# Scatters of a batch issued apart, and a shorter Newton chain, in a pre-norm attention and mixture-of-experts block

## The chip, the cores and the metric

One Trainium2 (trn2) chip, one core. The metric is the device time of one execution in microseconds. The kernel before was run three times: 590.86 us in the median, 589.6 to 592.45.

## What is computed

The input is `x` of 16 batches x 256 tokens x 128 features, in f32. The block is

- `x = x + attention(layernorm(x))`, with 16 heads of 8 features. The score is the covariance of centred q and k plus a product of their variances, then softmax over the keys, times v, times Wo.
- `x = x + moe(layernorm(x))`, with 8 experts of 512 hidden units and a shared expert. Each token goes to the two experts with the largest logits.

The change touches the second layer norm and the sending of its rows:

```
m, v = mean(x2), var(x2)                 # over the 128 features of a token
x2n  = (x2 - m) / sqrt(v + 1e-5)
logits = x2n @ Wg ; two largest -> experts of the token
xrows[slot(token, k)] = x2n[token]       # k = 0, 1: sorted by expert, in HBM
```

## The kernel before

The kernel has two phases: attention over 16 batches, with the second norm and the routing of each batch behind it, and then the experts, in tiles of 256 sorted rows.

**The batch loop.** Every engine runs the same loop of turns `i` from -2 to 19, each written out in steps `u` = 0 to 7. Turns -2 to 5 and 14 to 19 are written out, turns 6 to 13 run in a hardware loop with two turns a round (`run`, L262). A turn works on several batches at once: the first norm of batch `i+2` (L385, L629), its q and k (L635), the scores and maxima of batch `i` (L688, L941: 8 steps, two halves `q` of 128 tokens each, so 16 maxima a turn, each adding 1 to `max_r`), the exponentials and the product with v of batches `i-1` and `i-2` (L701, L498, L713), the residual of batch `i-2` (L796), the second norm of batch `i-3` (L395, L602, L609), and the sending of the rows of batch `i-4` (L422). The order on each engine is fixed by the program; semaphores tie the engines together.

**The second norm.** VectorE makes mean and variance (L806, L812) and, as a first guess of 1/sqrt, an integer y0 (L826, semaphore `y0_r`). GpSimd (POOL) makes three Newton steps of it for both halves at once (L399 to L403, tiles of 128 x 2), then `-mean*y` (L404, L405), 14 instructions of which each waits for the one before (class `Chain`). Then it writes the normalised rows twice, once for each expert of the token, into `xrow` (L410, `xrow_r`), and keeps a copy of x2 in `xs` (L413, `x2keep`). TensorE transposes the rows in step 4 (L602), ScalarE copies them out (L490), TensorE makes the logits in step 5 (L609), VectorE copies them (L843) and finds the two largest.

**POOL's order in a turn** (L443): first norm of batch `i+2` (L392, L393), rows of batch `i-3`, then `scatter` of batch `i-4`: copies of the logits and the largest values (L425, L426), and four indirect DMAs, one after the other (L433; two halves by two experts, 128 rows of 129 words each), then the copy of the transposed rows (`keep_columns`, L420, `xkeep`).

**What waits for POOL**: TensorE's L602 for `xrow_r` and L629 (step 3) for `xn_r`; VectorE's residual (L795, step 7) for `x2keep`; ScalarE's L490 for `xkeep` of the batch before; a tile of `xrow` is written again only when the scatters of two batches before have landed (`scat`, L408, L829).

**The experts** (L976): SP loads tiles of rows from `xrows`, TensorE multiplies (L1075 to L1085, 16 matmuls of L1085 a tile), POOL sends the results with indirect DMAs (L1293), two a tile. TensorE's clock and VectorE's work there are not touched by the change.

Of the kernel before, what the change touches and what calls it, by code (L numbers as in the profile page):

```python
# [29 lines left out]
ALU = mybir.AluOpType  # L30
# [3 lines left out]
P = 128  # L34
# [3 lines left out]
QT = S // P  # L38
# [3 lines left out]
UNITS = H // 2  # L42
# [4 lines left out]
TOPK = 2  # L47
# [8 lines left out]
XROWS = DUMMY + TT  # L56
# [56 lines left out]
def wait_apart(eng, passed, *waits):  # L113


    for sem, value in waits:
        wait(eng, sem, value)
        eng.sem_inc(passed, 1)
# [28 lines left out]
def block_kernel(nc, x, Wq, Wk, Wv, Wo, Wg, W1, b1, W2, b2, Ws1, bs1, Ws2, bs2, consts, out):  # L147
    ctx = ExitStack()
    with ctx:
        def sb(name, shape, dt=F32):  # L150
            return ctx.enter_context(nc.sbuf_tensor(name, shape, dt))
# [7 lines left out]
        xrows = nc.dram_tensor("xrows", [XROWS, XW], F32, kind="Internal").ap()  # L159
# [48 lines left out]
        onT = sb("onT", [P, S])  # L208
        x2 = sb("x2", [P, QT, E])
        st2, mv2 = sb("st2", [P, QT, 6]), sb("mv2", [P, QT, 2])  # L210
        ve2, y2, t2, nmr2 = sb("ve2", [P, QT]), sb("y2", [P, QT]), sb("t2", [P, QT]), sb("nmr2", [P, QT])
        xrow = [sb(f"xrow{i}", [P, QT, TOPK, XW]) for i in range(2)]
        idrun = sb("idrun", [P, QT * TOPK])
        x2nT = sb("x2nT", [P, S])
# [9 lines left out]
        slot = [sb(f"slot{i}", [P, QT * TOPK], I32) for i in range(2)]  # L224
# [23 lines left out]
        def has(i, lag):  # L248

            return 0 <= i - lag < B if isinstance(i, int) else True  # L250
# [5 lines left out]
        def pv_at(i, u):  # L256

            k = (u - 3) % UNITS
            b, lag = (i - 1, 1) if u >= 3 else (i - 2, 2)
            return b, (k // 2 if k % 2 else None), lag  # L260

        def run(eng, iteration, before=None):  # L262

# [20 lines left out]
        with nc.Block() as block:  # L284
# [82 lines left out]
            def _(pool):  # L367
# [26 lines left out]

                def rows_of_tokens(b, par):  # L395

                    pool.wait_ge(s["y0_r"], b + 1)
                    c = Chain(pool, s["n2c"], 14, b, s["passed"])
                    for _ in range(3):  # L399
                        c(nc.gpsimd.tensor_tensor(t2[:, :], y2[:, :], y2[:, :], ALU.mult))  # L400
                        c(nc.gpsimd.tensor_tensor(t2[:, :], t2[:, :], ve2[:, :], ALU.mult))
                        c(nc.gpsimd.tensor_scalar(t2[:, :], t2[:, :], -0.5, 1.5, ALU.mult, ALU.add))  # L402
                        c(nc.gpsimd.tensor_tensor(y2[:, :], y2[:, :], t2[:, :], ALU.mult))  # L403
                    c(nc.gpsimd.tensor_tensor(t2[:, :], mv2[:, :, 0], y2[:, :], ALU.mult))  # L404
                    c(nc.gpsimd.tensor_scalar(nmr2[:, :], t2[:, :], -1.0, 0.0, ALU.mult, ALU.add))  # L405
                    c.done()

                    wait_apart(pool, s["passed"], (s["scat"], 16 * QT * TOPK * (b - 1)))  # L408
                    for q in range(QT):
                        last = nc.gpsimd.tensor_scalar(xrow[par][:, q, :, 0:E], x2[:, q, :].unsqueeze(1).to_broadcast([P, TOPK, E]),  # L410
                                                       y2[:, q:q + 1], nmr2[:, q:q + 1], ALU.mult, ALU.add)
                    last.then_inc(s["xrow_r"], 1)
                    nc.gpsimd.tensor_copy(xs[:, bass.ds(QT * b, QT), :], x2[:, :, :]).then_inc(s["x2keep"], 1)  # L413

                def keep_columns(b):
# [3 lines left out]
                        pool.wait_ge(s["split_r"], 2 * (NE + 1))  # L419
                    nc.gpsimd.tensor_copy(x2nT_all[:, bass.ds(S * b, S)], x2nT[:, :]).then_inc(s["xkeep"], 1)  # L420

                def scatter(b, par):  # L422

                    pool.wait_ge(s["v8_r"], b + 1)
                    nc.gpsimd.tensor_copy(logits[:, bass.ds(QT * b, QT), :], lg[:, :, :])  # L425
                    nc.gpsimd.tensor_copy(top8[:, bass.ds(QT * b, QT), :], v8[:, :, :]).then_inc(s["keep_r"], 1)  # L426

                    wait_apart(pool, s["passed"], (s["slot_r"], b + 1), (s["id_r"], b + 1), (s["xrow_r"], b + 1),
                               (s["scat"], 16 * QT * TOPK * b))
                    for q in range(QT):  # L430
                        for k in range(TOPK):
                            n = q * TOPK + k
                            nc.gpsimd.indirect_dma_start(out=xrows, out_offset=bass.IndirectOffsetOnAxis(ap=slot[par][:, n:n + 1], axis=0),  # L433
                                                         in_=xrow[par][:, q, k, :], in_offset=None,
                                                         bounds_check=XROWS - 1, oob_is_err=False).then_inc(s["scat"], 16)

                def split_w1(e):
                    c = Chain(pool, s["split_r"], 2, e)
# [4 lines left out]
                def iteration(i, par):  # L443
                    nxt = 1 - par
                    if has(i, -2):
                        layer_norm_in(i + 2, par)
                    if has(i, 3):
                        rows_of_tokens(i - 3, nxt)
                    if has(i, 4):
                        scatter(i - 4, par)  # L450
                    if has(i, 3):
                        keep_columns(i - 3)
                    if isinstance(i, int) and 0 <= i <= 2:
                        if i == 0:
                            pool.wait_ge(s["w1_in"], 32)
                        for e in range(3 * i, 3 * (i + 1)):
                            split_w1(e)
# [865 lines left out]
```

## Time and profile before

| | |
|---|---|
| runs shown | 590.86 us median of 3 (589.6 to 592.45) |
| profiled execution | span 630.4 us from first to last instruction; no time of its own is listed beside it |
| TensorE (PE) busy | 510.3 us, 81% of the span |
| VectorE (DVE) busy | 389.0 us, 62% |
| ScalarE (ACT) busy | 323.9 us, 51% |
| GpSimd (POOL) busy | 271.6 us, 43% |
| mean granted TensorE clock | 0.948 of full speed |

Times in the trace are microseconds from the start of the span. A line of the timeline has the start, the duration, engine, line and operation, what is written and read, the count where several were merged, and in brackets the idle time of the engine before it with what ended it ("remote" stands for something that the profile does not know). A line of the windows has the stretch, its length, the busy time of each engine with its instructions in brackets, the granted TensorE clock as a share of full speed, the busy share of the DMA engines, and GB/s.

### The profile page before, as it was taken

What the parts mean: (1) busy time and instruction counts of PE and PEld (TensorE: products, weight loads), DVE (VectorE), ACT (ScalarE), POOL (GpSimd) and SP (SyncE); (2) the same over time, 40 slices, a digit from 0 to 9 for tenths busy, and PEclk for the clock granted to TensorE, in tenths of its full rate; (3) what the DMA queues carried; (4) which work ended last, traced back from release to release, by engine and by line L of the source; (5) the groups of instructions that cost most, each with busy time, mean ns of one, the idle gap of its engine ahead of it and who ended that gap; (6) DMA issues with size and microseconds to landing.
All of it is one profiled execution on the core that took longest, in us unless ns stands there. A gap on an engine that the chain in (4) does not pass through costs nothing.

```text
span 630.4 us, 14740 instructions
## 1 busy us (share of the span) xinstructions
PE 510.3 (81%) x4172; PEld 357.2 (57%) x4208; DVE 389.0 (62%) x1261; ACT 323.9 (51%) x731; POOL 271.6 (43%) x528
## 2 busy tenths in 40 slices
PE   3568989888788789878788878898899999999810
PEld 2223545545445445445444444898799988888710
DVE  4567678767657657766757755357465555555327
ACT  2215777666556556556556666443244444444414
POOL 4356122563254253354244345444035655556520
PEclk9988999999899899899889999898899999999975
DMA  8262333322211111211221100002302222222039
GB/s 241 67 200 57 88 97 88 98 57 55 58 55 50 55 53 50 57 56 50 65 74 38 43 20 18 18 6 82 86 26 79 67 65 74 63 72 71 25 118 283
DMA packets 67916, 46.08 MB, mean 73 GB/s; under 512 B 8867, under 2 KB 63499, under 8 KB 67868
## 3 DMA queue, kind: packets, MB, share of 16 engines
q1 hardware_dynamic: 63260, 37.06, 20.9%
q0 software_dynamic: 4608, 8.44, 4.1%
q8 instruction: 23, 0.38, 0.3%
q14 instruction: 25, 0.20, 0.1%
HBM read 25.32 MB, written 20.92 MB: 73 GB/s over the span
## 4 chain that ended last, share of the span: by engine, by line
PE 36%; issue 26%; POOL 14%; DVE 10%; DMA 5%; SPq 3%; another core or an unknown queue 2%; POOLq 2%; ACT 1%; DVEq 0%; ACTq 0%
PE ps L1085 17%; DVE negmax L941 3%; POOL xrows L433 3%; PE ps L1075 3%; PE ps L1077 3%; PE ps L1076 3%; PE ps L713 2%; PE ps L688 2%; DMA ka<-dk 2%; PE ps L701 2%; POOL t L400 1%; POOL y L403 1%; DMA xs<-L_attn_x 1%; POOL t L402 1%
## 5 line engine op out<-in xcount | busy, mean ns | idle before, releaser
L941 DVE TENSOR_REDUCE negmax<-ps 128x2 f32<-128x512 f32 x256 | 171.4, 680 | 95.4 <-PE ps L688 66.7
L498 ACT ACTIVATE probs<-ps 128x512 f32<-128x512 f32 x256 | 139.0, 594 | 65.1 <-PE ps L701 52.1
L688 PE MATMUL ps<-ka,qa 128*128 128x512 bf16 x220 | 79.7, 403 | 39.5 <-DVE negmax L941 25.1
L701 PE MATMUL ps<-qa,ka 128*128 128x256 bf16 x512 | 81.4, 276 | 10.6 <-DMA qa<-mT 6.6
L713 PE MATMUL ps<-probs,vx 128*32 128x256 f32 x1024 | 75.1, 410 | 0.0
L433 POOL DMA_INDIRECT xrows<-xrow,slot x64 | 63.6, 994 | 20.7 <-issue 20.7
L400 POOL TENSOR_TENSOR t<-y 128x2 f32<-128x2 f32 x48 | 9.7, 202 | 144.8 <-DVE y L826 139.1
L701 PEld LDWEIGHTS ps<-qa,ka 128*128 128x128 bf16 x512 | 45.0, 100 | 37.9 <-ACT probs L498 17.1
L1293 POOL DMA_INDIRECT orows<-vx,probs x40 | 41.9, 1047 | 56.4 <-DVE vx L1231 43.9
L688 PEld LDWEIGHTS ps<-ka,qa 128*128 128x128 bf16 x256 | 24.2, 100 | 70.8 <-DVE negmax L941 49.1
L1293 POOL DMA_INDIRECT orows<-vx,ka x40 | 41.4, 1036 | 30.0 <-DVE vx L1231 17.0
L713 PEld LDWEIGHTS ps<-probs,vx 128*32 128x32 f32 x1024 | 30.6, 114 | 22.0 <-issue 13.6
L513 ACT ACTIVATE oT<-ps 128x256 f32<-128x256 f32 x64 | 24.2, 378 | 28.1 <-PE ps L713 17.4
L1134 ACT ACTIVATE fill<-ps,probs 128x256 f32<-128x256 f32 x40 | 15.7, 474 | 31.5 <-PE ps L1085 28.1
L1134 ACT ACTIVATE fill<-ps,ka 128x256 f32<-128x256 f32 x40 | 15.7, 474 | 27.4 <-PE ps L1085 27.4
L582 PE MATMUL ps<-cst,oT 128*128 128x128 f32 x128 | 24.9, 277 | 1.7 <-DVE on L788 1.1
L1231 DVE TENSOR_TENSOR vx<-ps,ka 128x256 f32<-128x256 f32 x20 | 8.5, 423 | 27.9 <-PE ps L1085 20.9
L392 POOL TENSOR_TENSOR xn<-xs,y 128x256 f32<-128x256 f32 (+1 forms) x16 | 10.0, 625 | 33.4 <-DVE nmr L767 17.2
L1075 PE MATMUL ps<-xT,probs 128*128 128x256 bf16 x80 | 22.4, 280 | 2.4 <-DVE xT L1163 2.4
L1231 DVE TENSOR_TENSOR vx<-ps,probs 128x256 f32<-128x256 f32 x20 | 8.5, 424 | 23.6 <-PE ps L1085 23.6
L1085 PE MATMUL ps<-ka,hid 128*128 128x128 f32 x160 | 20.1, 279 | 3.3 <-DVE vx L1231 3.3
L1077 PE MATMUL ps<-xT,probs 128*128 128x256 bf16 x80 | 22.4, 280 | 0.0
(206 smaller groups left out, 1161.4 us busy)
## 6 DMA issues: line engine op xcount, KB each, us to landing
qa<-dq SPq DMA_DIRECT2D x32, 128.0 KB, 2.1
ka<-dk SPq DMA_DIRECT2D x128, 32.0 KB, 1.9
probs<-xrows SPq DMA_DIRECT2D x20, 129.0 KB, 2.1
ka<-xrows SPq DMA_DIRECT2D x20, 129.0 KB, 2.2
dq<-qk_parts SPq DMA_DIRECT2D x16, 128.0 KB, 2.3
dk<-qk_parts SPq DMA_DIRECT2D x16, 128.0 KB, 2.4
w1f<-L_ffn_W SPq DMA_DIRECT2D x1, 2048.0 KB, 8.9
records<-L_ffn_W SPq DMA_DIRECT2D x8, 256.0 KB, 3.1
```

Of the source, the lines that this page charges most:

```text
L433: nc.gpsimd.indirect_dma_start(out=xrows, out_offset=bass.IndirectOffsetOnAxis(ap=slot[par][:, n:n + 1], axis=0), in_=xrow[par][:, q, k, : ...
L498: nc.scalar.activation(probs[g % 2][:, 2 * (k % 2) + a, :, :].rearrange("p q t -> p (q t)"), ps_st[a], ACT.Exp).then_inc(s["exp_r"], 1)
L582: last = nc.tensor.transpose(bank[:, q * P:(q + 1) * P], oT[:, g, q * P:(q + 1) * P], con("ident"))
L688: nc.tensor.matmul(ps_s1[q][:, :, :], qa[par][:, g, q * P:(q + 1) * P], ka[par][:, g, j:j + 2, :], start=True, stop=True).then_inc(s["s1_p ...
L701: last = nc.tensor.matmul(ps_st[a][:, q * S:(q + 1) * S], ka[bp][:, g, j, q * P:(q + 1) * P], qa[bp][:, g, :], start=True, stop=True)
L713: last = nc.tensor.matmul(ps_pv[ROWS * j:ROWS * (j + 1), 0:S], vx[bp][:, q, HG * g + j, :], probs[g % 2][:, j, q, :], start=q == 0, stop=q ...
L941: nc.vector.tensor_reduce(negmax[:, q, 2 * u:2 * u + 2], ps_s1[q], AX.X, ALU.max, negate=True).then_inc(s["max_r"], 1)
L1075: nc.tensor.matmul(ps_h[m % 2][:, f, :], high[:, at], xT[m][:, 0, :], start=True, stop=False)
L1077: last = nc.tensor.matmul(ps_h[m % 2][:, f, :], low[:, at], xT[m][:, 0, :], start=False, stop=True)
L1085: last = nc.tensor.matmul(ps_y[:, q, :], hid[m % 2][:, f, q * P:(q + 1) * P], w[:, REC_W2 + f * E:REC_W2 + (f + 1) * E], start=f == 0, sto ...
L1134: last = nc.scalar.activation(hid[m % 2][:, f, :], ps_h[m % 2][:, f, :], ACT.Silu, bias=w[:, REC_B1 + f:REC_B1 + f + 1])
L1293: nc.gpsimd.indirect_dma_start(out=orows, out_offset=bass.IndirectOffsetOnAxis(ap=xg[j][:, q, E:XW].bitcast(I32), axis=0), in_=yb[j][:, q, ...
```

## The change

The Newton chain works on each half's single column with instructions that take two per-partition scalars: `t = y*y*h` and `y = (t + 1.5)*y`, where `h = -0.5*(v + eps)` is made once. Of each pair of instructions (one for each half) only the second is waited for, so 7 steps are counted in place of 14. The rows are `(x2 - mean)*y`, so that `nmr2` is gone.

The four scatters of a batch are four calls, and while there are maxima in the turn (turns up to 15) each waits for the first maximum of its own step: 2, 4, 5 and 7. Between them lie the copy of x2 (after the second) and the copy of the columns (after the third); the copies of logits and largest values come first, ahead of the Newton chain.

```diff
@@ tiles @@
-        ve2, y2, t2, nmr2 = sb("ve2", [P, QT]), sb("y2", [P, QT]), sb("t2", [P, QT]), sb("nmr2", [P, QT])
+        ve2, y2, t2, h2 = sb("ve2", [P, QT]), sb("y2", [P, QT]), sb("t2", [P, QT]), sb("h2", [P, QT])
+        SCATTER_AT = (2, 4, 5, 7)
@@ rows_of_tokens @@
-                    pool.wait_ge(s["y0_r"], b + 1)
-                    c = Chain(pool, s["n2c"], 14, b, s["passed"])
+                    wait_apart(pool, s["passed"], (s["y0_r"], b + 1))
+                    c = Chain(pool, s["n2c"], 7, b, s["passed"])
+                    c(nc.gpsimd.tensor_scalar(h2[:, :], ve2[:, :], -0.5, 0.0, ALU.mult, ALU.add))
                     for _ in range(3):
-                        c(nc.gpsimd.tensor_tensor(t2[:, :], y2[:, :], y2[:, :], ALU.mult))
-                        c(nc.gpsimd.tensor_tensor(t2[:, :], t2[:, :], ve2[:, :], ALU.mult))
-                        c(nc.gpsimd.tensor_scalar(t2[:, :], t2[:, :], -0.5, 1.5, ALU.mult, ALU.add))
-                        c(nc.gpsimd.tensor_tensor(y2[:, :], y2[:, :], t2[:, :], ALU.mult))
-                    c(nc.gpsimd.tensor_tensor(t2[:, :], mv2[:, :, 0], y2[:, :], ALU.mult))
-                    c(nc.gpsimd.tensor_scalar(nmr2[:, :], t2[:, :], -1.0, 0.0, ALU.mult, ALU.add))
+                        for q in range(QT):
+                            y = y2[:, q:q + 1]
+                            last = nc.gpsimd.tensor_scalar(t2[:, q:q + 1], y, y, h2[:, q:q + 1], ALU.mult, ALU.mult)
+                        c(last)
+                        for q in range(QT):
+                            y = y2[:, q:q + 1]
+                            last = nc.gpsimd.tensor_scalar(y, t2[:, q:q + 1], 1.5, y, ALU.add, ALU.mult)
+                        c(last)
                     c.done()
...
-                                                       y2[:, q:q + 1], nmr2[:, q:q + 1], ALU.mult, ALU.add)
+                                                       mv2[:, q, 0:1], y2[:, q:q + 1], ALU.subtract, ALU.mult)
                     last.then_inc(s["xrow_r"], 1)
+                def keep_tokens(b):
                     nc.gpsimd.tensor_copy(xs[:, bass.ds(QT * b, QT), :], x2[:, :, :]).then_inc(s["x2keep"], 1)
...
-                def scatter(b, par):
+                def keep_gates(b):
                     pool.wait_ge(s["v8_r"], b + 1)
                     nc.gpsimd.tensor_copy(logits[:, bass.ds(QT * b, QT), :], lg[:, :, :])
                     nc.gpsimd.tensor_copy(top8[:, bass.ds(QT * b, QT), :], v8[:, :, :]).then_inc(s["keep_r"], 1)
...
+                def scatter(i, par, n):
+                    b, (q, k) = i - 4, divmod(n, TOPK)
+                    if n == 0:
+                        wait_apart(pool, s["passed"], (s["slot_r"], b + 1), (s["id_r"], b + 1), (s["xrow_r"], b + 1),
+                                   (s["scat"], 16 * QT * TOPK * b))
+                    if has(i, 0):
+                        wait_apart(pool, s["passed"], (s["max_r"], QT * (UNITS * i + SCATTER_AT[n]) + 1))
+                    nc.gpsimd.indirect_dma_start(...).then_inc(s["scat"], 16)
...
@@ iteration @@
+                    if has(i, 4):
+                        keep_gates(i - 4)
                     if has(i, 3):
                         rows_of_tokens(i - 3, nxt)
-                    if has(i, 4):
-                        scatter(i - 4, par)
-                    if has(i, 3):
-                        keep_columns(i - 3)
+                    for n in range(QT * TOPK):
+                        if has(i, 4):
+                            scatter(i, par, n)
+                        if n == 1 and has(i, 3):
+                            keep_tokens(i - 3)
+                        if n == 2 and has(i, 3):
+                            keep_columns(i - 3)
```

## Rows read from the trace of the kernel before

**Rows 1.** The page's first line.
```profile
span 630.4 us, 14740 instructions
```
**Rows 2.** The windows: turn 3, turn 5, turns 6 to 13, turn 11.
```profile
85.35:104.67 19.32, 17.14 (x155) 10.28 (x155) 14.81 (x50) 13.28 (x29) 5.74 (x20) 1.00 0.25 72
...
124.57:145.22 20.65, 18.07 (x159) 10.46 (x161) 15.32 (x54) 13.71 (x30) 9.99 (x26) 1.00 0.29 80
145.22:332.49 187.27, 154.41 (x1254) 89.06 (x1273) 122.62 (x432) 109.51 (x233) 78.74 (x206) 0.94 0.20 56
...
263.04:285.43 22.39, 18.28 (x164) 10.84 (x166) 15.32 (x56) 13.96 (x30) 9.99 (x26) 1.00 0.19 53
```
**Rows 3.** The waits: who waited for whom, total, times, longest.
```profile
PE ps L602 <- POOL xrow L410: 8.2, 15, 2.0
```
**Rows 4.** The timeline from y0 to the rows, turn 9.
```profile
218.84 0.16 DVE L826 TENSOR_SCALAR y<-t 128x2 int32<-128x2 int32 x1
...
219.07 0.19 POOL L400 TENSOR_TENSOR t<-y 128x2 f32<-128x2 f32 x1 [9.77 <-DVE y L826]
...
224.00 0.19 POOL L405 TENSOR_SCALAR nmr<-t 128x2 f32<-128x2 f32 x1 [0.20 <-POOL t L404]
224.57 1.10 POOL L410 TENSOR_SCALAR xrow<-x,y,nmr 128x256 f32<-128x256 f32 x2 [0.37 <-POOL nmr L405]
...
225.95 0.19 POOL L425 COPY logits<-lg 128x16 f32 x1
226.08 0.19 POOL L426 COPY top<-v 128x16 f32 x1
```
**Rows 5.** The timeline beside the scatters of turn 8.
```profile
202.64 1.06 POOL L433 DMA_INDIRECT xrows<-xrow,slot  x1 [0.16 <-issue]
...
202.73 1.07 PE L713 MATMUL ps<-probs,vx 128*32 128x256 f32 x16
...
205.13 0.51 PE L609 MATMUL ps<-wg,x2nT 128*128 128x8 f32 x4
...
205.51 0.38 ACT L513 ACTIVATE oT<-ps 128x256 f32<-128x256 f32 x1 [1.75 <-remote]
...
206.56 0.97 POOL L433 DMA_INDIRECT xrows<-xrow,slot  x1 [0.30 <-issue]
...
208.39 0.17 DVE L843 COPY lg<-ps 128x16 f32<-128x16 f32 x1 [1.50 <-remote]
```
**Rows 6.** The timeline of the same steps in turn 3.
```profile
95.53 1.07 PE L713 MATMUL ps<-probs,vx 128*32 128x256 f32 x16
...
96.67 0.38 ACT L513 ACTIVATE oT<-ps 128x256 f32<-128x256 f32 x1
...
97.93 0.51 PE L609 MATMUL ps<-wg,x2nT 128*128 128x8 f32 x4
...
98.52 0.16 DVE L843 COPY lg<-ps 128x16 f32<-128x16 f32 x1
```
**Rows 7.** The windows: a stretch behind the scatters of turn 8.
```profile
209.90:213.30 3.40, 3.40 (x24) 1.71 (x23) 2.07 (x10) 1.47 (x3) 0.00 (x0) 0.50 0.40 109
```
**Rows 8.** The windows of L1085 alone, without and with POOL's sends (PE and PEld only).
```profile
456.89:493.36 36.47, 21.46 (x179) 20.52 (x177) 1.00 0.18 53
493.36:594.00 100.64, 54.33 (x439) 50.83 (x437) 1.00 0.23 66
```
**Rows 9.** The timeline of PE in turn 17.
```profile
396.58 0.44 PE L602 MATMUL ps<-cst,xrow 128*128 128x128 f32 x2 [2.02 <-POOL xrow L410]
...
398.64 3.11 PE L1085 MATMUL ps<-records,fill 128*128 128x128 f32 x16
...
403.51 1.95 PE L1085 MATMUL ps<-records,hid 128*128 128x128 f32 x16
```
**Rows 10.** The timeline of turn 8: the next layer norm's end, first maximum of step 7.
```profile
208.69 0.61 POOL L393 TENSOR_TENSOR xn<-xn,nmr 128x256 f32<-128x256 f32 x1 [0.17 <-POOL xn L392]
...
213.65 0.69 DVE L941 TENSOR_REDUCE negmax<-ps 128x2 f32<-128x512 f32 x1 [1.61 <-PE ps L688]
```

More of the change, by code:

```diff
@@ L426, in scatter @@
                     nc.gpsimd.tensor_copy(top8[:, bass.ds(QT * b, QT), :], v8[:, :, :]).then_inc(s["keep_r"], 1)
[L428 to L435, printed above, removed]
+                def scatter(i, par, n):
[5 more added lines that the diff above has]
+                        wait_apart(pool, s["passed"], (s["max_r"], QT * (UNITS * i + SCATTER_AT[n]) + 1))
+                    nc.gpsimd.indirect_dma_start(out=xrows, out_offset=bass.IndirectOffsetOnAxis(ap=slot[par][:, n:n + 1], axis=0),
+                                                 in_=xrow[par][:, q, k, :], in_offset=None,
+                                                 bounds_check=XROWS - 1, oob_is_err=False).then_inc(s["scat"], 16)
                 def split_w1(e):
```

## The prediction

> **What bounds the kernel now.** I read the windows by turn of the batch loop first, then the waits, then the timeline of one turn.
>
> The profiled execution spans 630.4 us [rows 1], the runs shown have a median of 590.86 us: the profiled one is 39.5 us, 6.7%, longer. No time of its own stands beside its span, so a sum made in the span may be brought to the median only where there is reason to think that its term exists in both.
>
> A turn runs from the first maximum of one batch to that of the next. Turn 3, which has every step but the scatters, takes 19.32 us; turn 5, written out, with the four scatters, 20.65; the eight turns of the hardware loop 187.27, or 23.41 each [rows 2]. So where the same steps cost 20.65 in one place they cost 2.8 us more in another, eight times over. Two things stand out in such a turn.
>
> First, TensorE waits for the normalised rows. PE's transposes (L602) sat idle for POOL's L410 15 times, 8.2 us in total [rows 3]. What they wait for is the Newton chain: the guess y0 is ready by DVE's L826 at 218.84 + 0.16, POOL takes its first step at 219.07, its fourteenth at 224.00, and starts the rows at 224.57 [rows 4]. PE's stream holds everything else of the turn behind that wait.
>
> Second, events of TensorE come late while the scatters run. In turn 8 the 16 matmuls of L713 end by the trace at 202.73 + 1.07 = 203.80, and ScalarE's L513, which waits for them alone, starts at 205.51: 1.71 late. L609 ends at 205.64, and VectorE's L843, which waits for it, starts at 208.39: 2.75 late. The four scatters lie from 202.64 to 207.53 [rows 5]. In turn 3, without scatters, the same pairs are 0.07 and 0.08 us apart [rows 6]. PE runs dry behind this, and from 209.90 to 213.30 its granted clock is 0.50, the lower of its two levels, 1.2 GHz [rows 7]. The mean of the loop's eight turns is 0.94; turn 11, whose clock stayed at 1.00, took 22.39 [rows 2]. So about 1.0 us of a loop turn is the clock (23.41 - 22.39) and about 1.7 the late events themselves (22.39 - 20.65).
>
> **Is that delay there when nothing is profiled?** The excess can be added up. The loop's eight turns are 8 x (23.41 - 19.32) = 32.7 over turn 3's pace, and turn 5 adds 1.3. Late in the kernel POOL sends expert rows by the same kind of DMA. Before these set in, 179 matmuls of L1085, 16 a tile, take 36.47 us, 3.26 a tile; with them 439 take 100.64, 3.67 a tile [rows 8], which over 27 tiles is 11.1 us. In total 45 us, against the 39.5 by which the span exceeds the median. A kernel in which every indirect DMA holds PE up so much cannot end at 590.86 unless nearly all of it is missing there. I take it that most of this delay belongs to the profiled execution. That is inferred, not shown.
>
> **Part 1, the Newton chain.** Removed: 14 dependent steps, 224.57 - 219.07 = 5.50 us to the rows, 0.39 a step. Added: one step for h2, then 3 times two pairs of one-column instructions, of which the second of each pair alone is waited for: 7 steps, 13 instructions. The row-sized L410 keeps its form (it now subtracts the mean and multiplies), the step for nmr is gone. The price of the second instruction in a pair is bounded below by L425 and L426, back to back at 225.95 and 226.08, 0.13 apart, and above by a whole step, 0.39 [rows 4]. That makes 7 x 0.39 + 6 x 0.13 = 3.5 us, or 13 x 0.39 = 5.1 us. I take 3.5, since L425 is nearest: also small, also not waited for by the next. The chain is 2.0 us shorter (at the other end 0.4). PE's waits at L602 are 0.5 us on average, and 2.02 at most, at 396.58 [rows 3, 9]; 2.0 less empties nearly all: -8.2. Behind the longest one L1085 takes 3.11 us at 398.64, in place of 1.95 at 403.51 [rows 9]: -1.2 if PE no longer stands idle there. What is late next are SP's loads and VectorE's maxima, so I let a fifth of these 9.4 go: **-7.5 us**. At the short end 0.4 of each wait still goes, 15 x 0.4 = 6, with a fifth less -4.8. Both terms lie on PE's stream, which the profile did not slow at L602, so I bring them to the median as they are.
>
> **Part 2, the scatters.** Their number stays: 4 a batch, 64 in all, of 0.97 to 1.06 us each on POOL. They move as follows. The first goes from behind the copies of rows and gates to right behind L410, because its own condition, the first maximum of step 2, is long past; the second waits for the first maximum of step 4, some 2 us later, the third for step 5, the last for step 7. The gates' copies move ahead of the Newton chain, into POOL's wait for y0, and cost nothing as long as that wait lasts. SP's queue is not passed. The added waits stand ahead of work on POOL: behind the second scatter's the copy to xs, which VectorE's residual needs in step 7; behind the third's the copy of columns, needed in the next turn; behind the last one's the next turn's layer norm. This last is the tight one. In turn 8 the first maximum of step 7 ends at 213.65 + 0.69 = 214.34; a scatter with its gap is 1.3, the two halves of the norm end 1.8 after the last scatter today, a column copy included [rows 5, 10]. So POOL is free by 217.4, and y0 comes at 219.00 [rows 4]: 1.6 us to spare, and PE needs xn later still. If that were gone, each turn would pay the difference in the chain.
>
> What the spreading brings has no row of its own. In the profiled execution it is bounded by nothing below and by the whole excess of the loop's turns over turn 5 above, 8 x 2.76 = 22 us; single scatters still hold events up, but PE should not run dry long enough to lose its clock. In the timed runs I take **-1.5 us**, near the lower end, because of the sum of excesses above. The Trainium skill, SBUF — State Buffer, section "Who interferes with whom", says that "DMA never contends with a compute engine" and that PE and ACT never wait on anyone. By that rule this term would be nil and the sum 583.4; the rows of turn 8 do not agree with it (1.71 and 2.75 us of lateness beside the scatters), in the profiled execution at least.
>
> **Sum:** 590.86 - 7.5 - 1.5 = 581.9 us. The profiled span should fall more, to about 605 (630.4 - 9.4 - two thirds of the 22 and turn 5's 1.3).
>
> **The rivals.**
> A. *The delays are real in every execution.* For it: they are in the trace, and the loop's turns repeat them. Against it: the sum of excesses. Then the spreading earns 8 to 22 us on top of part 1: 561 to 575 us.
> B. *Part 1 is hidden, part 2 does not spread.* PE's 0.5 us at L602 is short; a load of ka or the maxima may come last right behind it. And the first two scatters still stand within some 2 us of each other. Against it: VectorE and ScalarE both idle for PE in that step. It would give 588 to 592 us.
> C. *Slower: the last scatter delays the maxima's turn.* At step 7 it falls on the end of the batch, where matrix, maxima, their transposes and the mT load follow each other with nothing beside. Were PE's events held there by the 1.71 us of one scatter [rows 5] in the 12 turns that are paced (4 to 15), this is +20.5, less 7.5: 604 us. It decides from (7.5 + 3)/12 = 0.9 us a turn upward. Against it: in turn 5, four scatters together cost 1.33 us over turn 3 [rows 2].
>
> **Chances.** Forecast (577 to 587): 0.50. A: 0.20. B: 0.18. C: 0.12. Half a per cent, 2.95 us, is about what a measurement can tell from no change. Faster than 587.9: the forecast and A, 0.70; the same: B, and a small part of the others, 0.18; slower than 593.8: C, 0.12. The likeliest case's own range is 577 to 587. For 8 in 10 I go down into A, to 564, and up over B, to 592; what is left out is the far half of A and C.
>
> **What would show it.** In the profile of after: 13 instructions from y0 to the rows in about 3.5 us; PE's wait at L602 nearly gone, in all 16 turns; L433 at four places of a turn; L513 and L843 no more than about 1 us behind their matmuls; a granted clock of 1.00 through the loop; loop turns near 20.5 us. The forecast is wrong if L602 still waits, if the time falls by as much as the span (then A), or if a wait of PE on mT or of POOL's norm grows in step 7 or 0 (then C).

## The result and the profile after

The changed kernel takes **625.93 us** in the median of 4 runs (622.79 to 629.49), the kernel before 590.23 in the runs beside it (587.92 to 592.45). The ratio is 1.061, 95% interval 1.0556 to 1.0664: slower by 6%. The forecast was 581.9, its range 564 to 592: wrong in sign, and past the slower rival's 604 as well.

The profiled execution of after spans 622.3 us; that run took 624.1. It does not compare with the 630.4 of [rows 1]: that profiled execution of before was a slower one than the runs, as a second profile of the same kernel shows (585.0, first experiment). Rows of before are therefore taken from that second profile where times of turns are compared.

The windows of after by turn: turn 5, turns 6 to 13, turn 11, as in [rows 2].

```profile
127.51:150.68 23.17, 19.75 (x160) 11.04 (x161) 16.04 (x56) 14.05 (x30) 12.39 (x26) 0.93 0.26 71
150.68:326.60 175.92, 150.78 (x1273) 86.95 (x1274) 126.65 (x435) 109.29 (x232) 99.24 (x201) 0.97 0.21 58
262.88:284.09 21.21, 18.25 (x162) 10.69 (x163) 15.51 (x57) 13.14 (x29) 12.12 (x25) 1.00 0.19 53
```

A loop turn takes 175.92 / 8 = 21.99 us. POOL is busy 12.1 us in turn 11, where it had 9.99 [rows 2]. The waits of after show who waits for that; the line answers to [rows 3]:

```profile
PE ps L618 <- POOL xrow L415: 30.5, 16, 3.7
```

TensorE's wait for the rows, which the change was to remove, went from 8.2 us to 30.5. POOL's groups of after, each form apart (times count, busy us, mean ns of one, idle before), say why:

```profile
L415 POOL TENSOR_SCALAR xrow<-x,mv,y 128x256 f32<-128x256 f32 x32 | 39.0, 1219 | 5.4 <-POOL y L409 5.4
L405 POOL TENSOR_SCALAR t<-y,h 128x1 f32<-128x1 f32 x96 | 33.2, 356 | 10.2 <-POOL y L409 6.8 <-POOL h L401 3.4
L409 POOL TENSOR_SCALAR y<-t,y 128x1 f32<-128x1 f32 x96 | 24.7, 269 | 10.7 <-POOL t L405 10.7
```

The rows (L415) have the same shape as L410 had, but one takes 1219 ns, where a pair of L410 took 1.10 us [rows 4]. The one-column instructions take 356 and 269 ns, where a two-column one took 0.19 us [rows 4]. The timeline from y0 to the rows, turn 8, beside [rows 4]:

```profile
199.78 0.19 POOL L401 TENSOR_SCALAR h<-ve 128x2 f32<-128x2 f32 x1 [1.56 <-DVE y L842]
200.18 0.66 POOL L405 TENSOR_SCALAR t<-y,h 128x1 f32<-128x1 f32 x2 [0.21 <-POOL h L401]
201.05 0.50 POOL L409 TENSOR_SCALAR y<-t,y 128x1 f32<-128x1 f32 x2 [0.21 <-POOL t L405]
...
205.09 2.44 POOL L415 TENSOR_SCALAR xrow<-x,mv,y 128x256 f32<-128x256 f32 x2 [0.37 <-POOL y L409]
...
207.59 0.44 PE L618 MATMUL ps<-cst,xrow 128*128 128x128 f32 x2 [1.62 <-POOL xrow L415]
```

Seven steps take 205.09 - 199.78 = 5.31 us, fourteen took 5.50. The rows then take 2.44 in place of 1.10. From the first step to finished rows this is 7.75 against 6.60: the rows come **1.15 us later**, where they were to come 2 us earlier.

In some turns more is lost. In turn 9 TensorE idles 1.74 us at L618, and its next matmuls are long. The timeline, then the windows of that stretch (its PEclk is the third number from the end):

```profile
229.29 0.44 PE L618 MATMUL ps<-cst,xrow 128*128 128x128 f32 x2 [1.74 <-POOL xrow L415]
...
231.52 1.22 PE L651 MATMUL ps<-xnT,wqT 128*128 128x256 f32 x2
```

```profile
229.29:233.50 4.21, 4.21 (x27) 2.44 (x28) 0.00 (x0) 1.75 (x4) 2.49 (x3) 0.65 0.10 31
```

The granted clock is 0.65 there, a mean of full speed (2.4 GHz) and its lower level (1.2 GHz). In turn 8, with 1.62 us of idle time at the same place, L651 took 0.70 and the clock stayed at 1.00. It stayed there in turn 11 too (last line of the windows by turn), although L618 idles 1.74 us there as in turn 9. So the length of this one wait does not decide whether the clock falls, and what does is not shown. From the maximum ahead of this idle time to the next one turn 9 takes 6.21 us and turn 11 4.62, so where the clock falls it costs about 1.6 us on top. Of turns 4 to 13, four show it (5, 6, 7 and 9).

The end of a turn changed as well. The timeline of after, turn 8:

```profile
216.62 0.98 POOL L444 DMA_INDIRECT xrows<-xrow,slot  x1 [2.89 <-DVE negmax L957]
...
216.98 0.65 DVE L969 CAST m_parts<-negmax 128x32 bf16<-128x32 f32 x1
...
217.62 0.63 POOL L394 TENSOR_TENSOR xn<-xs,y 128x256 f32 x1
217.66 0.64 DVE L973 TENSOR_TENSOR m_parts<-negmax,m_parts 128x32 bf16<-128x32 f32 x1
```

The last scatter now stands in step 7, and the next turn's norm behind it. VectorE's two steps from the maxima to `m_parts` take 0.65 and 0.64 us here, against 162 and 192 ns in the kernel before (first experiment).

### The profile page after: what moved, and what is told of

It is laid out like the page before. It is cut to its first block, busy times and chain, and to the rows that moved or that the text cites. A ratio compares the mean times of both kernels' runs of the same rounds, so it can differ in the third digit from the quotient of the medians.

```text
span 622.3 us, 14692 instructions
## 1 busy us (share of the span) xinstructions
PE 509.6 (82%) x4208; PEld 357.0 (57%) x4208; DVE 393.8 (63%) x1261; ACT 324.9 (52%) x731; POOL 312.8 (50%) x512
## 4 chain that ended last, share of the span: by engine, by line
PE 52%; issue 12%; POOL 11%; DVE 11%; DMA 6%; SPq 4%; POOLq 1%; ACT 1%; DVEq 1%; ACTq 0%
PE ps L1101 15%; PE ps L729 7%; POOL t L405 4%; PE ps L704 4%; PE ps L717 4%; PE ps L1091 4%; PE ps L1093 4%; PE ps L1092 4%; DVE negmax L957 3%; POOL xrow L415 3%; POOL y L409 3%; DMA ka<-dk 2%; PE ps L665 2%; PE ps L651 2%; DMA xs<-L_attn_x 2%
## 5 line engine op out<-in xcount | busy, mean ns | idle before, releaser
L704 PE MATMUL ps<-ka,qa 128*128 128x512 bf16 x256 | 88.3, 397 | 17.0 <-DVE negmax L957 8.2
L729 PEld LDWEIGHTS ps<-probs,vx 128*32 128x32 f32 x1024 | 30.5, 113 | 21.5 <-issue 13.0
L415 POOL TENSOR_SCALAR xrow<-x,mv,y 128x256 f32<-128x256 f32 x32 | 39.0, 1219 | 5.4 <-POOL y L409 5.4
L405 POOL TENSOR_SCALAR t<-y,h 128x1 f32<-128x1 f32 x96 | 33.2, 356 | 10.2 <-POOL y L409 6.8
L401 POOL TENSOR_SCALAR h<-ve 128x2 f32<-128x2 f32 x16 | 3.0, 191 | 61.7 <-DVE y L842 61.7
L618 PE MATMUL ps<-cst,xrow 128*128 128x128 f32 x32 | 7.8, 329 | 30.5 <-POOL xrow L415 30.5
L409 POOL TENSOR_SCALAR y<-t,y 128x1 f32<-128x1 f32 x96 | 24.7, 269 | 10.7 <-POOL t L405 10.7
L394 POOL TENSOR_TENSOR xn<-xs,y 128x256 f32<-128x256 f32 (+1 forms) x16 | 9.9, 621 | 33.6 <-DVE nmr L783 17.3
L1150 ACT ACTIVATE hid<-ps,probs 128x256 f32<-128x256 f32 x40 | 15.7, 476 | 17.5 <-PE ps L1101 17.5
```

The source lines that it names most:

```text
L405: last = nc.gpsimd.tensor_scalar(t2[:, q:q + 1], y, y, h2[:, q:q + 1], ALU.mult, ALU.mult)
L409: last = nc.gpsimd.tensor_scalar(y, t2[:, q:q + 1], 1.5, y, ALU.add, ALU.mult)
L704: nc.tensor.matmul(ps_s1[q][:, :, :], qa[par][:, g, q * P:(q + 1) * P], ka[par][:, g, j:j + 2, :], start=True, stop=True).then_inc(s["s1_p ...
L729: last = nc.tensor.matmul(ps_pv[ROWS * j:ROWS * (j + 1), 0:S], vx[bp][:, q, HG * g + j, :], probs[g % 2][:, j, q, :], start=q == 0, stop=q ...
L1150: last = nc.scalar.activation(hid[m % 2][:, f, :], ps_h[m % 2][:, f, :], ACT.Silu, bias=w[:, REC_B1 + f:REC_B1 + f + 1])
```

## The experiments

Theory P held that the long span of before belonged to that one execution. The change's own loss had two theories: **R**, the new instruction forms of the norm are slow on POOL, and **S**, the scatters apart meet VectorE at the turn's end. Either could be all of it.

**1. The kernel before again** (no edit).

> The kernel before, unchanged, profiled once more. The kernel after has a span of 622.3 us beside a time of 624.1, so its profiled execution is no longer than its time. Theory P: the late TensorE events beside the scatters belonged to that one execution of the kernel before, not to the kernel; then this one's span is near 588 us and a loop turn lasts 19.5 to 20.5 us. Rival Q: the profile always costs this kernel some 40 us; then the span is near 630 again with turns of 23.4 us while the time is near 590.

Measured: 586.8 us in the profiled run, span 585.0. The windows of turns 6 to 13, and the wait of [rows 3]:

```profile
145.63:303.11 157.48, 145.13 (x1274) 84.94 (x1274) 122.97 (x433) 109.04 (x233) 78.71 (x206) 1.00 0.24 65
```

```profile
PE ps L602 <- POOL xrow L410: 8.1, 16, 1.5
```

The loop's turns take 19.69 us, not 23.41, at a clock of 1.00. Beside a scatter ScalarE now starts right behind TensorE (timeline, turn 8):

```profile
195.46 1.07 PE L713 MATMUL ps<-probs,vx 128*32 128x256 f32 x16
196.68 0.38 ACT L513 ACTIVATE oT<-ps 128x256 f32<-128x256 f32 x1 [0.18 <-PE ps L713]
196.73 0.98 POOL L433 DMA_INDIRECT xrows<-xrow,slot  x1 [0.30 <-issue]
```

Theory P holds. The 1.71 and 2.75 us of [rows 5] aren't there: L843 starts 0.09 us after L609 ends in this turn. Every other profiled execution, too, has a span 1.8 to 1.9 us shorter than its time, so the profile as such does not cost 40 us. What made the first one so long stays open. The wait at L602 is the same, 8.1 us. The last wait for the rows ends at 388.09 here and at 425.35 in after, 37.3 us apart, just as the spans are (585.0 and 622.3). So the change costs all of its time in the batch loop and none in the experts behind it. Also of this profile, VectorE's groups within the loop:

```profile
L957 DVE TENSOR_TENSOR m_parts<-negmax,m_parts 128x32 bf16<-128x32 f32 x8 | 1.5, 192 | 0.0
L953 DVE CAST m_parts<-negmax 128x32 bf16<-128x32 f32 x8 | 1.3, 162 | 0.0
```

**2. The scatters apart alone.** The change without its first part:

```diff
-                    c = Chain(pool, s["n2c"], 7, b, s["passed"])
+                    c = Chain(pool, s["n2c"], 14, b, s["passed"])
...
-                                                       mv2[:, q, 0:1], y2[:, q:q + 1], ALU.subtract, ALU.mult)
+                                                       y2[:, q:q + 1], nmr2[:, q:q + 1], ALU.mult, ALU.add)
```

> Part 2 alone: the four scatters apart, with the old Newton chain of 14 steps and the old row instruction. Theory F (GpSimd's new instructions are slow: 356, 269 and 1219 ns in the profile after, where 0.19 and 553 stood before): nearly all of the 36 us is part 1, so this is within 6 us of 590. Theory S (the last scatter, in step 7, meets the casts of the maxima: the cast that took 0.16 us takes 0.65 beside it, and the turn's last gap grows from 1.67 to 2.53 us in most paced turns): 12 turns x 0.9 = 10 us slower, near 601.

Measured: 593.73 us, ratio 1.0064 (1.0039 to 1.0089), with 589.33 before beside it: +4.4. Turns 6 to 13 take 161.70 us, 4.2 more than in experiment 1. VectorE's groups in the loop, and the timeline of the end of turn 8, with the turn's last maximum and the next turn's first:

```profile
L970 DVE TENSOR_TENSOR m_parts<-negmax,m_parts 128x32 bf16<-128x32 f32 x8 | 4.4, 548 | 0.0
L966 DVE CAST m_parts<-negmax 128x32 bf16<-128x32 f32 x8 | 3.3, 406 | 0.0
```

```profile
204.59 0.68 DVE L954 TENSOR_REDUCE negmax<-ps 128x2 f32<-128x512 f32 x1
...
205.23 0.98 POOL L441 DMA_INDIRECT xrows<-xrow,slot  x1 [2.89 <-DVE negmax L954]
...
205.59 0.64 DVE L966 CAST m_parts<-negmax 128x32 bf16<-128x32 f32 x1
...
206.23 0.62 POOL L394 TENSOR_TENSOR xn<-xs,y 128x256 f32 x1
206.26 0.65 DVE L970 TENSOR_TENSOR m_parts<-negmax,m_parts 128x32 bf16<-128x32 f32 x1
...
207.12 0.65 DVE L954 TENSOR_REDUCE negmax<-ps 128x2 f32<-128x512 f32 x1
```

The cast ends at 206.23, 0.02 us after the scatter (206.21), and L970 at 206.91, 0.06 after the norm's operation (206.85). The chain from the turn's last maximum to the next turn's first runs through both. From the start of the one (204.59) to that of the other (207.12) it takes 2.53 us, and 1.67 where the two are short. Turns 4, 6, 8, 10 and 12 show 2.53, which over the 2.02 (turn 4) and 1.67 of before is 0.5 + 4 x 0.86 = 3.9 us, nearly all of the +4.4. In the odd turns the end of the turn takes what it took before, 2.05 us in turn 9: there the cast runs its 0.16 us beside the same scatter, L970 takes 0.51, and the maximum had 0.37 us to spare. In both kinds of turn the cast starts 0.36 us after the scatter, so its place does not tell them apart. Nor do the buffers, which alternate with the turns: in turn 14 the cast takes 0.20 us, and in after that of turn 5 takes 0.65. Why it is held in one turn and not in the next stays open. Theory F's number holds (within 6 us of 590). Theory S is right on what is held, but with 4.4 of its 10 us, since half of the turns escape.

**3. The norm's part alone**, the scatters in a row as before:

```diff
-        SCATTER_AT = (2, 4, 5, 7)
...
+                def scatter(b, par):
...
+                    for q in range(QT):
+                        for k in range(TOPK):
```

> Part 1 alone: the new chain of 7 steps and the new row instruction, scatters in a row as before. Theory F: the rows are ready 1.2 us later a turn, TensorE waits 30 us in place of 8 for them and its clock falls behind that wait; 615 to 626 us. Theory S: part 1 costs only what TensorE's wait shows at full clock, 22 us at most, so 605 to 612, and part 2 the rest.

Measured: 619.82 us, ratio 1.0521 (1.0459 to 1.0584): +30.5. The wait and the group of the rows:

```profile
PE ps L605 <- POOL xrow L413: 30.0, 16, 3.4
```

```profile
L413 POOL TENSOR_SCALAR xrow<-x,mv,y 128x256 f32<-128x256 f32 x32 | 39.0, 1220 | 5.5 <-POOL y L407 5.5
```

Theory F holds; S falls, since 30.5 is more than the 22 that the longer wait makes by itself (30.0 - 8.1). The mean granted clock is 0.951, against 0.965 in experiment 1. Of the two theories on the loss, R has 30.5 and S 4.4, together 34.9 of the 35.7 that the change costs. Theory R carries nearly all.

**4. The old row operation in the changed kernel**, with `nmr2` made in two more steps:

```diff
-                    c = Chain(pool, s["n2c"], 7, b, s["passed"])
+                    c = Chain(pool, s["n2c"], 9, b, s["passed"])
...
-                                                       mv2[:, q, 0:1], y2[:, q:q + 1], ALU.subtract, ALU.mult)
+                                                       y2[:, q:q + 1], nmr2[:, q:q + 1], ALU.mult, ALU.add)
```

> The kernel after with the row instruction of the kernel before (times y, plus nmr2; two more steps in the chain make nmr2), all else as after. Theory F, row form: the row instruction goes back from 1219 to 553 ns, 1.33 us a turn less, two steps of 0.39 more; 0.55 us a turn, 9 us in all, and more where the clock no longer falls (1.7 us in the turns that lose it): 600 to 617 us. If the time of the row instruction does not depend on its two operations, it stays near 1219 ns and the time rises to 633 or more.

Measured: 607.7 us, ratio 1.0295 (1.0245 to 1.0345). That is +18.4 over the 589.33 before beside it. A row operation takes 570 ns, the wait is 20.3 us. So about 17 us come back in spite of two added steps, and the pair (subtract, mult) is the larger part of theory R.

**5. The last scatter a step earlier**, on experiment 2:

```diff
-        SCATTER_AT = (2, 4, 5, 7)
+        SCATTER_AT = (2, 4, 5, 6)
```

> The scatters apart as in the run with part 2 alone, old chain and old row form, but the last scatter is paced by step 6 of the maxima and not by step 7. Theory S (part 2 costs because the last scatter and the first operation of the next norm meet VectorE's casts at the end of the turn): the cast of m_parts goes back to 0.16 us, the last gap between maxima in the even loop turns from 2.53 to 1.67 us, and the time from 593.7 to 587 to 589 us, no more than the kernel before. Rival (spreading the scatters costs wherever the last one stands, because each meets VectorE's casts of some step): the gaps grow somewhere else by as much and the time stays at 592 to 595 us.

Measured: 589.79 us, ratio 1.0027 (1.0007 to 1.0047), +1.8 over the 588.01 before. VectorE's groups in the loop, then the timeline of turn 8 where the last scatter went:

```profile
L970 DVE TENSOR_TENSOR m_parts<-negmax,m_parts 128x32 bf16<-128x32 f32 x8 | 1.5, 190 | 0.0
L966 DVE CAST m_parts<-negmax 128x32 bf16<-128x32 f32 x8 | 1.3, 160 | 0.0
```

```profile
201.74 0.98 POOL L441 DMA_INDIRECT xrows<-xrow,slot  x1 [0.72 <-issue]
...
202.10 0.64 DVE L883 TENSOR_TENSOR taken<-onehot 128x16 bf16<-128x16 f32 x1
```

Theory S holds for the end of the turn: the casts are short, the gap is back to 1.67. The rival has a point too. The scatter now holds L883, which ends at 202.74, 0.02 after it. It is the same alternation as in experiment 2 with another operation: L883 takes 0.64 us in the even turns of the loop and 0.17 to 0.20 in the odd ones. The group has a mean of 325 ns here and 175 in experiment 1. From the last maximum of step 6 to the first of step 7 turn 8 takes 1.39 us in place of 1.03, and the whole turn 19.66 in place of 19.36. Most of part 2's loss is gone, not all.

**6. The rows by (add, mult)**, alone, on the kernel before. The mean's negative is made beside the chain:

```diff
-                    c = Chain(pool, s["n2c"], 14, b, s["passed"])
+                    c = Chain(pool, s["n2c"], 12, b, s["passed"])
+                    nc.gpsimd.tensor_scalar(nmr2[:, :], mv2[:, :, 0], -1.0, 0.0, ALU.mult, ALU.add)
...
-                    c(nc.gpsimd.tensor_tensor(t2[:, :], mv2[:, :, 0], y2[:, :], ALU.mult))
-                    c(nc.gpsimd.tensor_scalar(nmr2[:, :], t2[:, :], -1.0, 0.0, ALU.mult, ALU.add))
...
-                                                       y2[:, q:q + 1], nmr2[:, q:q + 1], ALU.mult, ALU.add)
+                                                       nmr2[:, q:q + 1], y2[:, q:q + 1], ALU.add, ALU.mult)
```

> The kernel before with one change to the second layer norm: the rows are (x - mean) * y by the pair (add, mult), with the mean's negative set beside the chain, and the chain has 12 steps, not 14. Theory A (only a subtraction as first operation is slow on GpSimd): the row operation takes 0.55 to 0.60 us as the old pair (mult, add) does, the rows are ready about 0.7 us earlier in a turn, the wait of TensorE on the rows falls from 8.1 us toward 1 us, and the time is 581 to 586 us. Rival B (every pair but mult followed by add is slow): the row operation takes 1.22 us, the rows are ready about 0.6 us later, and the time is 600 to 608 us.

Measured: **581.75 us**, ratio 0.9887 (0.9864 to 0.9909), faster by 1.1%. The wait, POOL's group of the rows, and the windows of turns 6 to 13:

```profile
PE ps L601 <- POOL xrow L409: 2.6, 5, 1.5
```

```profile
L409 POOL TENSOR_SCALAR xrow<-x,nmr,y 128x256 f32<-128x256 f32 x32 | 17.7, 558 | 5.5 <-POOL y L404 5.5
```

```profile
145.18:300.34 155.16, 141.47 (x1254) 85.04 (x1274) 123.39 (x432) 109.09 (x233) 77.07 (x198) 1.00 0.25 66
```

Theory A holds and B falls: this pair costs what (mult, add) does. The same formula with an addition beats both kernels; its gain over before comes from the two steps that it saves. Whether the subtraction or the place of its operand was slow is left to experiment 9.

**7. A chain of 11 steps in two-column operations**, on the kernel before, with `nm = -mean` and `h = -0.5*(v + eps)` made ahead:

```diff
+                        nc.gpsimd.tensor_tensor(t2[:, :], y2[:, :], y2[:, :], ALU.mult)
+                        nc.gpsimd.tensor_tensor(u2[:, :], y2[:, :], h2[:, :], ALU.mult)
+                        c(nc.gpsimd.tensor_scalar(w2[:, :], y2[:, :], 1.5, 0.0, ALU.mult, ALU.add))
+                        c(nc.gpsimd.tensor_tensor(t2[:, :], t2[:, :], u2[:, :], ALU.mult))
+                        c(nc.gpsimd.tensor_tensor(y2[:, :], t2[:, :], w2[:, :], ALU.add))
...
+                    c(nc.gpsimd.tensor_tensor(nmr2[:, :], nm2[:, :], y2[:, :], ALU.mult))
```

> The kernel before with the chain of the second layer norm rewritten in two-column tensor operations alone: y*y, y*h and 1.5*y go ahead uncounted, so that an iteration has two or three counted steps and the whole chain 11; the rows keep (mult, add). Theory (the wait on the rows is set by the length of the chain plus one row operation, and only one-operand or two-column forms at 0.20 us are cheap): 17 short operations at 0.2 us and 11 counted steps at 0.39 us at most give 4.5 to 5.5 us against 5.5 us, so the wait of 8.1 us shrinks by as many tenths of a us a turn, and the time is 582 to 589 us. Rival (the step's wait, not the operation, sets the price, so 11 steps for 14 take 1.2 us): the rows come 1.2 us earlier and the wait of TensorE on the rows is gone, 580 to 583 us.

Measured: 588.62 us, ratio 1.0001 (0.9986 to 1.0016): no change. One iteration in its timeline:

```profile
190.21 0.20 POOL L402 TENSOR_TENSOR t<-y 128x2 f32<-128x2 f32 x1 [0.18 <-POOL h L400]
190.37 0.19 POOL L403 TENSOR_TENSOR u<-y,h 128x2 f32<-128x2 f32 x1
190.53 0.19 POOL L404 TENSOR_SCALAR w<-y 128x2 f32<-128x2 f32 x1
190.90 0.20 POOL L405 TENSOR_TENSOR t<-t,u 128x2 f32<-128x2 f32 x1 [0.18 <-POOL w L404]
```

An uncounted operation costs 0.16 us, a counted one 0.37. From its first operation (189.69) to the rows (195.09) this chain takes 5.40 us against 5.50: three waits less, four operations more. The theory holds at the long end of its 4.5 to 5.5 us, the wait did not shrink (8.5 us against 8.1), and the rival falls: fewer steps are no gain if they hold more work.

**8. The changed kernel with (add, mult).**

```diff
+                    nc.gpsimd.tensor_scalar(nm2[:, :], mv2[:, :, 0], -1.0, 0.0, ALU.mult, ALU.add)
...
-                                                       mv2[:, q, 0:1], y2[:, q:q + 1], ALU.subtract, ALU.mult)
+                                                       nm2[:, q:q + 1], y2[:, q:q + 1], ALU.add, ALU.mult)
```

> The changed kernel with one operation of its rows exchanged: the negative of the mean is set beside the chain (one short operation of 0.19 us), and the rows are (x + nm) * y by (add, mult) and not (x - mean) * y by (subtract, mult); the chain of 7 steps and the pacing stay. Theory (the row form is most of the loss, and the chain of 7 steps with its one-column operations is worth nothing against 14): the rows take 0.56 us each, 1.3 us a turn less than in the changed kernel, the wait of TensorE on them falls from 30.5 to 8 to 14 us, and the time is 591 to 598 us, about that of part 2 alone. Rival (the one-column operations are a large part of the loss by themselves): the wait stays over 16 us and the time over 600 us.

Measured: 593.64 us, ratio 1.0106 (1.0068 to 1.0144). Its wait:

```profile
PE ps L619 <- POOL xrow L416: 10.6, 15, 2.4
```

That is +5.5 over the 588.18 before beside it, where the change had +35.7 and the scatters alone +4.4. So one operation exchanged brings about 30 of the 36 us back and leaves about what the scatters cost. From POOL's first step to the rows it takes 5.48 us in turn 8, against 5.50 before. The theory holds: the chain of 7 steps is worth nothing against 14, and costs little by itself.

**9. The subtraction with an operand of its own.** Experiment 6, with the mean copied to `nmr2`:

```diff
-                    nc.gpsimd.tensor_scalar(nmr2[:, :], mv2[:, :, 0], -1.0, 0.0, ALU.mult, ALU.add)
+                    nc.gpsimd.tensor_scalar(nmr2[:, :], mv2[:, :, 0], 1.0, 0.0, ALU.mult, ALU.add)
...
-                                                       nmr2[:, q:q + 1], y2[:, q:q + 1], ALU.add, ALU.mult)
+                                                       nmr2[:, q:q + 1], y2[:, q:q + 1], ALU.subtract, ALU.mult)
```

> The chain of 12 steps and the scatters in a row, as in the run with rows by (add, mult), but the mean itself stands in its own narrow tile and the rows are (x - mean) * y by (subtract, mult). Theory A (the subtraction is what is slow): the row operation takes 1.2 us again, rows are ready 1.3 us later a turn than with (add, mult), and the time is 598 to 608 us. Rival B (the operand taken out of the statistics tile was slow): the row operation takes 0.55 to 0.60 us, and the time is 580 to 584 us.

Measured: 607.19 us, ratio 1.0324 (1.0281 to 1.0367); the wait is 20.4 us, and POOL's group of the rows:

```profile
L409 POOL TENSOR_SCALAR xrow<-x,nmr,y 128x256 f32<-128x256 f32 x32 | 39.1, 1225 | 5.5 <-POOL y L404 5.5
```

Theory A holds. The operation is slow, not the operand's place: 25 us between two kernels that differ in a sign.

**10. Experiments 5 and 6 together** (`SCATTER_AT` (2, 4, 5, 6), rows by (add, mult), chain of 12).

> The rows by (add, mult) with the chain of 12 steps and the scatters apart with the last at step 6, together. If the two parts add, 581.8 us and the 1.6 us that the scatters apart cost alone: 582 to 585 us. Theory T (earlier rows free the scatters' cost, since the batch's second pair no longer delays the rows): 578 to 581 us. Rival U (the scatters apart meet the rows' consumers now that these are earlier): over 585 us.

Measured: 581.77 us, ratio 0.9897 (0.987 to 0.9925). That lies just below the additive 582 to 585, level with experiment 6 (0.9887). Of the 1.8 us that the scatters cost in experiment 5 none shows here, but the two intervals do not tell 1 or 2 us apart. Spreading the scatters brings nothing at its best.

**11. Eleven forms on POOL by themselves**, four of each ahead of the kernel before. Three of them:

```diff
+                    last = nc.gpsimd.tensor_scalar(wide[:, j, :], pin[:, :], pc[:, 0:1], pc[:, 1:2], ALU.mult, ALU.add)
+                    last = nc.gpsimd.tensor_scalar(wide[:, j, :], pin[:, :], pc[:, 0:1], pc[:, 1:2], ALU.mult, ALU.subtract)
+                    last = nc.gpsimd.tensor_tensor(wide[:, j, :], pin[:, :], pin[:, :], ALU.subtract)
```

> The kernel before, with 44 instructions on GpSimd ahead of its first ones: eleven forms, four of each, on tiles of their own, 128x256 or one column wide. Only their durations count, not the kernel's time. Theory A (subtraction is slow wherever it stands): with two per-partition scalars (mult, add), (add, mult) and (mult, mult) take 0.55 us on 128x256, (subtract, mult) and (mult, subtract) 1.2 us, and a subtraction of two tensors more than their addition. Rival B (subtraction is slow only as the first of a pair): (mult, subtract) takes 0.55 us and the tensors' subtraction as long as their addition. On one column: with two per-partition scalars 0.35 us, with two constants 0.19 us, and two tensors multiplied 0.19 us; rival: all one-column forms take 0.35 us, and the width of two columns was what made the others short.

POOL's groups of the first 60 us. With two per-partition scalars L374 is (mult, add), L378 (add, mult), L382 (subtract, mult), L386 (mult, subtract), L390 (mult, mult). L394 adds and L398 subtracts two tensors. On one column L402 is (mult, add) and L406 (subtract, mult), both with two per-partition scalars; L410 has two constants, L414 multiplies two tensors.

```profile
L382 POOL TENSOR_SCALAR wide<-pin,pc 128x256 f32<-128x256 f32 x4 | 4.9, 1238 | 0.1
L386 POOL TENSOR_SCALAR wide<-pin,pc 128x256 f32<-128x256 f32 x4 | 4.8, 1222 | 0.1
L398 POOL TENSOR_TENSOR wide<-pin 128x256 f32<-128x256 f32 x4 | 2.3, 612 | 0.1
L394 POOL TENSOR_TENSOR wide<-pin 128x256 f32<-128x256 f32 x4 | 2.3, 611 | 0.1
L378 POOL TENSOR_SCALAR wide<-pin,pc 128x256 f32<-128x256 f32 x4 | 2.2, 573 | 0.1
L390 POOL TENSOR_SCALAR wide<-pin,pc 128x256 f32<-128x256 f32 x4 | 2.2, 555 | 0.1
L374 POOL TENSOR_SCALAR wide<-pin,pc 128x256 f32<-128x256 f32 x4 | 2.2, 545 | 0.1
L406 POOL TENSOR_SCALAR thin<-pc 128x1 f32<-128x1 f32 x4 | 1.4, 367 | 0.1
L402 POOL TENSOR_SCALAR thin<-pc 128x1 f32<-128x1 f32 x4 | 1.3, 341 | 0.1
L410 POOL TENSOR_SCALAR thin<-pc 128x1 f32<-128x1 f32 x4 | 0.6, 190 | 0.1
L414 POOL TENSOR_TENSOR thin<-pc 128x1 f32<-128x1 f32 x4 | 0.6, 193 | 0.1
```

Both theories are half right. On 128x256, in a pair with per-partition scalars, the subtraction doubles the time in either place (1238 and 1222 against 545 to 573); between two tensors it costs nothing (612 and 611). On one column it adds little (367 against 341), so its price grows with the width of the tile. The narrow forms are as expected: not the width of one column makes them long (190, 193), but the per-partition scalars (341 with two; L409 of after, with one, 269).

## Why the prediction was wrong

**What bounds the turn: right.** The prediction's place was TensorE's wait for the rows behind the Newton chain. The runs bear it out from both sides. In experiment 6 the rows start 5.00 us after POOL's first step in place of 5.51; turns 6 to 13 take 155.16 us by its windows against 157.48, which is 0.29 of those 0.51 us a turn. The wait falls by 5.5 us and the time by 6.3, near the prediction's short end (rows 0.4 us earlier, -4.8). In the change, 1.15 us later rows cost 21.99 - 19.69 = 2.3 us a loop turn, of which the scatters' 0.5 and the turns with the lower clock are a part.

**"The row-sized L410 keeps its form": the step that failed.** Its shape was kept, its pair of operations was not. The step set the new (subtract, mult) equal to (mult, add), for which alone the trace had a row. Measured: 1219 ns for 553, 2 x 0.67 = 1.3 us a turn on the very path that the wait was read from. No bound was given, though it was a new operation on the tightest path. Experiment 8 shows what it was worth: with it mended, 626 becomes 593.6.

**The chain, 3.5 us with 5.1 as the upper end: mis-sized.** Measured 5.31, outside the bounds. The 0.13 of a second instruction came from L425 and L426, which are copies; experiment 7 shows nearly that (0.16) for plain two-column operations, but the new ones take 356 and 269 ns because of their per-partition scalars. The upper end failed for the same reason: 0.39 is the step of a 0.19 us instruction. By measured rows a pair of L405 and its wait is 0.87 us and one of L409 0.71: 3 x 1.58, with 0.40 ahead and 0.16 more at the rows' start, is 5.3. So half the steps bought 0.19 us, where 2.0 were expected.

**The scatters, -1.5 us: wrong in sign.** Measured +4.4 alone. The place was rival C's, the last scatter at step 7, where "matrix, maxima, their transposes and the mT load follow each other". The mechanism was not. C took TensorE's events to be held by 1.71 us; what is held is VectorE, for the rest of a scatter and then for the norm's first operation, 0.86 us in every second turn: under the 0.9 us from which C was to decide, and in half the turns. The step that said that POOL would be free early enough was right (in the loop of experiment 2 POOL still waits 1.5 to 2.2 us for y0) and beside the point: it asked who waits for POOL, not what VectorE does while POOL works. The clock had nothing to give back: in the loop of experiment 1 it is 1.00.

**The lateness of TensorE's events: right where it was inferred.** Experiment 1 shows it. The sum of excesses (45 us against 39.5) had told it from the span alone, and rival A falls with it. The Trainium skill, SBUF — State Buffer, "Who interferes with whom", would have made this term nil. Its rule that TensorE and ScalarE wait for no one agrees with experiment 1 (0.18 us). The same section says that VectorE and GpSimd share a pair of ports under an exclusive lock. That agrees with VectorE's operations ending 0.02 to 0.06 us after POOL's in experiments 2 and 5, and it speaks against the change. The odd turns do not agree with it: there the cast ran its 0.16 us beside a scatter that had begun 0.36 us earlier. The prediction used the first rule and not the second.

**The range** ended at 592 and left the slower case 0.12, since both ends of part 1 were gains. That followed from the two steps above.

## What to carry to other kernels

Count operations, not steps: a fused instruction saves something only if its duration, with these operations and these kinds of operands, is known from a row, and on the path that sets the turn a pair without a row wants an upper bound of its own (here 1219 ns stood against 553). On GpSimd write `x + (-m)` in place of `x - m` where two per-partition scalars are applied to wide rows, and keep a short chain in two-tensor or constant forms. Before a long GpSimd instruction is moved, look at which of VectorE's operations from SBUF will stand beside it, since in this case some of these waited until it ended.

## What was not expected of the hardware

- On GpSimd a `tensor_scalar` of 128x256 in f32 with two per-partition scalars takes 545 to 573 ns for (mult, add), (add, mult) and (mult, mult), and 1222 to 1238 with a subtraction in either place; a subtraction of two tensors takes the 612 ns of their addition. Why is open.
- On one column it takes 190 ns with two constants, 269 with one per-partition scalar and 341 to 367 with two.
- In every second turn of the loop VectorE's cast from SBUF and its `tensor_tensor` in SBUF were held to the end of an indirect DMA's issue (0.64 us for 0.16 and 0.18), and in the others only the operation behind the cast was (0.51 for 0.19). Its `tensor_tensor` was also held by a GpSimd `tensor_tensor` (0.65 for 0.19). The maxima, which read PSUM, show none of it: 0.68 us beside the scatter and away from it.
